# Reordering sigmoids, products and projections around a double-buffered gate row in a two-layer triangle kernel

## The diff under test

The gate-row copy of ScalarE (`spread`) moves one tick later where the "p" steps run with chunks, and behind both sigmoids of the tick; its source has two buffers, the second in `staged`, which leaves 5 places instead of 7 for the tiles of `x`. The loads of these tiles in the "p" steps are issued two ticks later. `gate_out` goes between the two sigmoids. On TensorE the projections of a tick go ahead of the gate product. On VectorE the second product goes between the two halves of the statistics, or, for chunks that make both operands together, ahead of them.

```diff
-P_LAGS = dict(stats=0, root=0, centre=0, norm=1, turn=1, turn_out=2, mix=2, spread=-1,
-              gate=1, gate_out=3, scale=3, load=0, residual=4, store=5, gate_load=-3, project=0, gates=1, make=1)
+P_LAGS = dict(stats=0, root=0, centre=0, norm=1, turn=1, turn_out=2, mix=2, spread=0,
+              gate=1, gate_out=3, scale=3, load=2, residual=4, store=5, gate_load=-3, project=0, gates=1, make=1)
-PLACES = RING + STAGED - 1
+PLACES = RING + 1
...
     "p alone": dict(P_LAGS, centre=1, norm=2, turn=2, turn_out=3, mix=3, spread=0, gate=2, gate_out=3, scale=4,
-                    load=0, residual=4, store=5),
+                    load=2, residual=4, store=5),
...
-        gchunk = xt[:, 0].rearrange("p g j r -> p (g j r)")
+        gchunks = [xt[:, 0].rearrange("p g j r -> p (g j r)"),
+                   staged[:, 1:STAGED - 1].rearrange("p n k -> p (n k)")]
...
-            return gchunk if w < CHUNKS else chunk[:, w % 2]
+            return gchunks[w % 2] if w < CHUNKS else chunk[:, w % 2]
...
-                sp.wait_ge(gate_spread, after(w - 1 if w < CHUNKS else w - 2))
+                sp.wait_ge(gate_spread, after(w - 2))
...
# ScalarE, in each tick
-                for m in due("gate_out", t):
-                    gate_out(m)
+                if not due_halves("gates", t):
+                    for m in due("gate_out", t):
+                        gate_out(m)
...
                 for h in due_halves("gates", t):
                     gates(h)
+                    if h % 2 == 0:
+                        for m in due("gate_out", t):
+                            gate_out(m)
+                if due_halves("gates", t):
+                    for m in due("spread", t):
+                        if m % 2 == 0:
+                            spread_gate(m)
...
                 for m in due("spread", t):
-                    if m % 2 == 0:
+                    if m % 2 == 0 and not due_halves("gates", t):
                         spread_gate(m)
...
# VectorE
                 for c in range(0, COLS, 2):
                     if c:
                         root_in_gap()
+                    if c == COLS // 2 and between is not None:
+                        make(between)
...
-                for h in halves[:-1]:
+                steps = due("stats", t)
+                split_by = halves[-1] if len(halves) == 2 and len(steps) == 1 and not together(halves[-1]) else None
+                all_first = len(halves) == 2 and together(halves[-1])
+                for h in halves if all_first else halves[:-1]:
                     make(h)
                     root_in_gap()
-                for m in due("stats", t):
-                    statistics(m)
+                for m in steps:
+                    statistics(m, split_by)
...
                 for h in halves[-1:]:
-                    make(h)
-                    root_in_gap()
+                    if not all_first and split_by is None:
+                        make(h)
+                        root_in_gap()
...
# TensorE
-                for m in due("gate", t):
-                    gate_product(m)
+                if not due_halves("project", t):
+                    for m in due("gate", t):
+                        gate_product(m)
...
                 for h in due_halves("project", t):
                     if h not in ahead:
                         project(h)
+                if due_halves("project", t):
+                    for m in due("gate", t):
+                        gate_product(m)
```

More of the change, by code:

```diff
@@ L504, in newton_of @@
             return newton_p if 2 * pair < X_BASE else newton_b
-        staged_tiles = staged[:, :, :].rearrange("p n k -> p (n k)").bitcast(F32).rearrange(
-            "p (n t c) -> p n t c", t=COLS, c=C)
+        staged_tile = staged[:, 0].bitcast(F32).rearrange("p (t c) -> p t c", c=C)
         def tile_of(m):
             n = place(m)
-            return xin[:, n] if n < RING else staged_tiles[:, n - RING]
+            return xin[:, n] if n < RING else staged_tile
         def centred_in(m):
@@ L1150, in mask_unit, with statistics @@
                     [P, high_kh - low_kh, CG // 2, P]), ALU.mult).then_inc(masked_v, 1)
-            def statistics(m):
+            def statistics(m, between=None):
                 kind, _, _, c0 = step(m)
```

## What the kernel has to compute

```python
# layer 0
zn = norm(x) * ln_w + ln_b
a = (zn @ W_ap + b_ap) * sigmoid(zn @ W_ag + b_ag) * mask
b = (zn @ W_bp + b_bp) * sigmoid(zn @ W_bg + b_bg) * mask
x1 = x + einsum('bikc,bkjc->bijc', a, b) @ W_z + b_z
# layer 1
xn = norm(x1) * ln1_w + ln1_b
left  = sigmoid(xn @ left1) * (xn @ left2)
right = sigmoid(xn @ right1) * (xn @ right2)
p = norm(einsum('nsre,nkre->nske', left, right)) * ln2_w + ln2_b
out = x1 + (p @ out_w) * sigmoid(xn @ gate)
```

## Baseline

| what | value |
|---|---|
| time, median of 3 | 916.48 us (913.28 to 916.72) |
| profiled execution, its own time | 915.87 us |
| its span | 914.1 us |
| TensorE matmul busy | 793.5 us (87%) |
| VectorE busy | 666.6 us (73%) |
| ScalarE busy | 593.9 us (65%) |
| GpSimd busy | 591.5 us (65%) |
| DMA, mean over the span | 232 GB/s |
| DMA in the slices at 708 and 731 us | 277 and 299 GB/s, 8 and 9 tenths busy |

### Profiler output for the unedited kernel

The page is one execution under the profiler, slowest core; times in us unless marked ns, Lnnn a source line. Parts: engine busy times, 40 slices in busy tenths (PEclk is TensorE's granted clock), DMA queues, the critical chain, the costliest instruction groups (busy, mean ns, idle before and its releaser), DMA issues.

```text
span 914.1 us, 25162 instructions
## 1 busy us (share of the span) xinstructions
PE 793.5 (87%) x9246; PEld 761.6 (83%) x9246; DVE 666.6 (73%) x1967; ACT 593.9 (65%) x816; POOL 591.5 (65%) x581
## 2 busy tenths in 40 slices
PE   3766667798989999799999999999999999899775
PEld 3665557798988999799988888988899899899775
DVE  6999998984998399845677886078815885167696
ACT  3999896476774378435677666377635774367575
POOL 6889996432895089706996666157723774179786
PEclk9999999899998999999999999999999999999999
DMA  4447665899993389678767699579934895967684
GB/s 136 108 119 212 195 204 168 282 311 346 323 348 115 102 265 352 200 259 319 214 190 236 205 300 342 205 226 289 292 119 137 277 299 156 325 229 231 208 271 159
DMA packets 154448, 211.89 MB, mean 232 GB/s; under 512 B 10712, under 2 KB 92888, under 8 KB 152280
## 3 DMA queue, kind: packets, MB, share of 16 engines
q1 hardware_dynamic: 153764, 210.21, 71.6%
q10 hardware_dynamic: 564, 0.08, 0.1%
HBM read 126.37 MB, written 83.89 MB: 230 GB/s over the span
## 4 chain that ended last, share of the span: by engine, by line
PE 33%; DVE 16%; issue 16%; POOL 13%; ACT 10%; DMA 8%; SPq 3%; POOLq 0%; DVEq 0%; ACTq 0%
PE bank L1442 14%; DVE stats L1175 7%; POOL rstd L841 5%; PE ps_w L1491 4%; PE bank L1421 4%; PE bank L1422 3%; PE ps_t L1465 3%; POOL words L860 3%; DMA staged<-in_x_dram 2%; DMA xt<-xt 2%; POOL xin L873 2%; DMA chunk<-xt 2%; ACT xt L984 2%; ACT sig L948 2%; POOL words L867 1%
## 5 line engine op out<-in xcount | busy, mean ns | idle before, releaser
L1442 PE MATMUL bank<-rhs,lhs 128*128 128x128 f32 x1536 | 228.5, 282 | 13.5 <-issue 5.1
L1442 PEld LDWEIGHTS bank<-rhs,lhs 128*128 128x128 f32 x1536 | 201.5, 197 | 15.1 <-issue 6.6
L841 POOL TENSOR_TENSOR rstd<-var,minus_half 128x8 f32<-128x8 f32 x112 | 193.2, 1725 | 8.8
L839 POOL TENSOR_TENSOR var<-stats,c_eps 128x8 f32<-128x8 f32 x112 | 24.1, 216 | 219.4 <-DVE stats L1175 219.3
L948 ACT ACTIVATE sig<-bank 128x512 f32<-128x512 f32 x192 | 113.0, 608 | 38.9 <-PE bank L1422 38.7
L867 POOL TENSOR_TENSOR words<-words 128x504 bf16<-128x504 f32 x96 | 104.9, 1093 | 48.5 <-DVE words L1261 47.8
L984 ACT ACTIVATE xt<-ps_x 128x1024 bf16<-128x1024 bf16 x96 | 98.2, 1023 | 44.5 <-PE ps_x L1502 39.3
L860 POOL TENSOR_TENSOR words<-xin,stats 128x504 f32<-128x504 f32 x101 | 106.2, 1052 | 12.6 <-PE ps_x L1502 7.7
L1502 PE MATMUL ps_x<-ident_b,words 128*128 128x128 bf16 x1024 | 81.6, 225 | 33.5 <-POOL words L867 31.3
L1175 DVE BATCH_NORM_STATS2 stats<-xin 128x6 f32<-128x128 f32 x404 | 99.5, 288 | 8.6 <-DMA xin<-in_x_dram 8.5
L1491 PE MATMUL ps_w<-w_out,opair 128*128 128x128 f32 x704 | 97.4, 281 | 9.1 <-ACT opair L968 9.0
(11 more groups left out here) (166 smaller groups left out, 2207.0 us busy)
## 6 DMA issues: line engine op xcount, KB each, us to landing
chunk<-xt SPq DMA_DIRECT2D x80, 512.0 KB, 4.7
xt<-xt SPq DMA_DIRECT2D x64, 512.0 KB, 5.3
xin<-in_x_dram SPq DMA_DIRECT2D x101, 256.0 KB, 3.7
x<-xin SPq DMA_DIRECT2D x37, 256.0 KB, 4.5
xin<-x SPq DMA_DIRECT2D x37, 256.0 KB, 4.7
out_dram<-xin SPq DMA_DIRECT2D x37, 256.0 KB, 4.3
spill<-lhs SPq DMA_DIRECT2D x8, 1024.0 KB, 6.0
chunk<-xcol SPq DMA_DIRECT2D x16, 512.0 KB, 4.8
```

Of the source, the lines that this page charges most:

```text
L841: g.tensor_tensor(rstd[:, m % 2], var[:, m % 2], minus_half[:, :], ALU.pow).then_inc(rooted, 1)
L1442: last = mm(bank[:, n], operand_of(q // 4, "lhs", kh)[:, c, :], operand["rhs"][:, kh, c, :], start=kh == 0, stop=kh == HALVES - 1)
```

## Timing with the edit

The kernel now needs 1.3% less time.

| what | before | after |
|---|---|---|
| time, median of 4 | 916.6 us (913.28 to 919.46) | 904.66 us (899.82 to 910.54) |
| ratio | | 0.9874, 95% interval 0.9836 to 0.9911 |
| span of the profiled execution | 914.1 us | 902.8 us |

The account below looks back on a forecast made before the run. It took a loop of TensorE's projection, ScalarE's sigmoid and VectorE's product to set the pace in the final steps beside projections. 916.5 - 9 - 3.5 = 904, plus 2 for new stalls: 906 us, range 897 to 915.

Parts of the forecast that it names:

- Where and how much: Two stretches of final steps beside projections: late sigmoids cost VectorE 7.0 us; about 4.5 us back in each, 9 us together.
- The stretches for which nothing was forecast: Stages that only contract, the last quarter alone and steps bound by GpSimd: should stay as they are.
- What opens the loop: ScalarE in the two stretches: the 1.90 us gate-row copy stands ahead of the sigmoids; taking them first returns about 4.5 us each.
- The second buffer and the later copy: ScalarE's gate-row copy: its input gets a second buffer, as part of the change; no size of its own.
- Projections ahead of gate products: TensorE in the two stretches: projections may start before the gate products, as part of the change; no size of its own.
- allowance of 2 us for new stalls: Whole kernel: 2 us added to the summed 904 us for new stalls, giving 906 us.
- The second product ahead of the statistics: Input step every other tick: product waits behind 0.88 us of statistics; 0.2 to 0.3 us for some 16 steps, 3 to 4 us.
- The rival: Both stretches: copy ahead of the turned tile's eviction delays TensorE's output product, giving 927 us; slower by over 0.5%: chance 0.10.
- Fewer places for the input tiles: Input-tile loads: fewer places should cost nothing, since the loads still have two ticks.

## Looking back

### Why the time was predicted right and its cause was not

The main cause of the measured gain is the gate's sigmoid, moved behind the first of the tick's two bank sigmoids on ScalarE. The two stretches of final steps beside projections are called the two stretches here: TensorE projects into one of two PSUM banks, ScalarE takes the sigmoid, VectorE multiplies, and the bank is free again. With this move alone in the kernel before, the kernel took 0.9901 of its time (0.9862 to 0.9940), and the two stretches fell from 73.6 and 72.6 us to 69.8 and 70.0. With everything else of ScalarE's part but this move, and the copy at its old place at the end of a tick, they took 72.0 each and the kernel 0.9974 (0.9948 to 1.0001). Two ticks without a wait for a load take 8.42 us before and 7.92 with this move alone. The operation that was moved stood here in the kernel before, between the copy's start at 716.67 and the bank sigmoid at 718.96 us:

```profile
718.48 0.59 ACT L1005 ACTIVATE words<-ps_x 128x512 f32<-128x512 f32 x1
```

Point by point:

- **Where and how much: right, the size in part by luck.** The forecast was 906 us and 904.66 were measured. It put 9 us on the two stretches, and they gave 5.0 + 4.0 us. It named the loop of TensorE's projection, ScalarE's sigmoid, VectorE's product and the bank's reuse as what sets the pace there; the waits of that loop are what went away. But the 4.5 us a stretch were set by judgement, as a part of the 7.0 us of late sigmoids, and laid to another operation; ScalarE's part alone gave 6.0 and 5.0 us, and TensorE's new order, counted as a help, took 1.0 to 1.4 back. The stretches for which nothing was forecast went by +4.4, -3.5, -1.6 and smaller amounts and happened to add up to about zero.
- **What opens the loop: wrong, the step that failed.** The forecast said that the gate-row copy of 1.90 us ahead of the sigmoids holds the loop up, and that taking the sigmoids ahead of it frees them. With the copy put back to the end of its tick, straight ahead of the next tick's sigmoids, and the rest of ScalarE's part kept, the stretches took 68.6 and 68.5 us: against 67.6 with the sigmoids first, the order is worth 1.0 us a stretch out of the 6.0 and 5.0 that ScalarE's part gave. What had been overlooked is the 0.59 us operation between the copy and the first bank sigmoid, the gate's own sigmoid. The loop had slack for most of the copy but not for what came on top: the copy ahead of the sigmoids makes two ticks 7.93 us instead of 7.76, and the first sigmoid 0.48 us later makes them 8.42. Seven such pairs, from the first of a stretch's eight copies to the last, are 3.4 us a stretch, and taking the sigmoid's move out of that kernel cost 3.4 and 3.5.
- **The second buffer and the later copy (the forecast gave the copy's input a second buffer as part of the help): of little weight.** Together, with the later loads, they took the stretches from 73.6 and 72.6 to 72.0 and 72.0. In the kernel before, ScalarE's copy waited 5.3 us in seven times for its row's load in both stretches, and with the sigmoid moved alone 3.8 us in nine; in the kernel after it waits for none there. But the whole change with one buffer again has no such wait either and takes 67.6 and 68.6, so the buffer isn't needed for that.
- **Projections ahead of gate products: wrong sign.** The forecast listed this as part of the help. With TensorE's old order put back the stretches took 67.2 us each instead of 68.6; the kernel took 906.98 us, which does not show the difference. In the steady ticks TensorE is full with either order (7.74 to 7.77 us for two ticks). At the head of a stretch it waits for a bank, and with the gate product behind the projections it has nothing to do meanwhile: 2.03 us of idle weight loads in one piece, where the old order has waits of 0.82, 0.67 and 0.20. Right behind that piece the granted TensorE clock fell from 1.00 to 0.50, its lower level of 1.2 GHz, in both stretches of the kernel after (602.0 to 605.4 and 697.5 to 700.9 us). In the three kernels with this order the wait came in all six stretches and the fall in four; one of them, with one buffer for the gate row, took 67.6 us in the stretch without it and 68.6 in the stretch with it. With TensorE's old order the clock did not fall in either stretch of any kernel. The forecast's sum had no term of its own for this; its allowance of 2 us for new stalls happens to be of that size.
- **The second product ahead of the statistics: right in kind, smaller in size.** Forecast 3 to 4 us, measured 105.4 to 103.1. Two ticks went from 6.09 us (507.13 to 513.22 between evictions of ScalarE) to 5.92 or 5.93 (508.48 to 514.41), so 0.17 and not 0.2 to 0.3 us for each step. Twelve steps of the sixteen repeat at this period, which makes 2.0 us. TensorE's weight load still starts late, 0.46 us instead of 0.59. With VectorE's old order the stretch took 105.1 again.
- **The rival, that the copy ahead of the eviction of the turned tile would hold up TensorE: did not happen.** In the kernel after, the eviction starts at 645.44, as the copy ends, and TensorE has no gap around it; the move of the copy gained 1.0 us a stretch, where the rival had the kernel slower by some 10 us.
- **Fewer places for the input tiles: free, as forecast.** Alone they gave 0.9988 (0.9959 to 1.0018).

For one stretch, with a mean of 73.1 us before, the separate runs give: the gate's sigmoid about -3.3, the later copy with its second buffer about -1.1, sigmoids ahead of the copy -1.0, VectorE's order 0 to -0.4, TensorE's order +1.0 to +1.4. The sum is close to the measured 68.6. Each term is a difference between neighbouring kernels, one profiled execution each, so the terms of ScalarE's part add up by construction.

Two other stretches scatter with no edit that explains it, and the traces show with what they go. The last contraction took 61.0 us before and 57.4 after, but 57.4 also in the kernel that only had fewer places and 62.0 in the one with ScalarE's part alone. At its head ScalarE's copy waits for the load of its first gate row, 2.52 us before and 0.60 after, and TensorE behind it waits 3.76 and 1.84. In the ten kernels these waits of TensorE are 1.8 to 2.2 us where the stretch took 57.4 to 57.8, and 2.8 to 4.2 where it took 59.2 to 62.0; in five of the latter six, the kernel before among them, the granted clock then fell to 0.50. So the 3.5 us that this stretch gained go with an earlier landing of one load and a clock that did not fall, and no part of the change is shown to cause them. The second stretch of input steps with chunks took 65.1 us before and 66.5 to 69.5 in all the others. There VectorE waits 0.7 us for loads of input tiles in the kernel before and 3.5 after, and the clock fell once in eight of the nine others and not before. What makes the loads land later stays open, and so does the share of each of the two.

With the moved sigmoid alone the span fell by 10.5 us, of which its two stretches gave 6.4 and the last contraction 3.2; the latter can't be credited to the move.

The copy's size fits the Trainium skill, page "ScalarE: Activation LUTs", section "What ACT_TABLE_LOAD costs": an ACTIVATE with immediate scale and bias takes 186 ns and 0.833 ns for each element of a partition, and neighbours overlap by about 93 ns. For 2048 elements that is an estimate of 1.89 us, and the trace has 1.90; for 512 elements the estimate is 0.61, and the trace has 0.60, with starts 0.48 to 0.50 us apart, a little closer than that page's overlap makes them.

### What to carry to other kernels

In a loop that goes through several in-order engines, list everything that stands ahead of the loop's operation in each queue and ask of each item whether the loop has slack for it; the longest item need not be the one that hurts, and moving a short one behind the first operation of the loop may bring most of the gain. A filler that needs no result of the loop belongs where the engine would wait anyway: the gate product of TensorE did more good ahead of the projections. When a stretch grows and its idle time does not, look at the granted clock. When a change has several parts, a right total says nothing on which part gave it. A run with one part alone does, and a run with all but that part confirms it.

### What the runs showed of the hardware

At the head of the two stretches a wait of TensorE's weight loads of 2.0 us was followed in four cases of six by a granted clock of 0.50, the lower of its two levels (1.2 GHz), and then by 1.00 again. In the kernel with one buffer for the gate row, where one of the two waits was followed by it and the other was not, the stretch with the fall was 1.0 us longer. No time shows as idle for it: against the kernel with TensorE's old order, the same 986 weight loads of the first stretch were busy 66.3 instead of 65.0 us.

The same work can differ by several us a stretch from one kernel to the next with no edit that explains it: the second stretch of input steps took between 65.1 and 69.5 us in ten profiled kernels, and the last contraction 57.4 to 62.0. Both go with how long loads are waited for and with whether the granted clock fell behind the wait; in the slowest of the ten, VectorE waited 3.3 us in two times for tiles of the input in the second stretch of input steps, and 0.7 us in one in the fastest. Neither was tested by an edit. Differences below that size were judged only in stretches where the ticks repeat, at 7.76, 7.93 or 8.42 us for two of them.
